# Two ternary weight tiles per step, made ahead of the additions and transposed inside the first product

### Which function is being tuned?

```python
def _ternary(w):
    scale = jnp.maximum(jnp.mean(jnp.abs(w)), 1e-08)
    return jnp.clip(jnp.round(w / scale), -1.0, 1.0)      # value of the forward pass
h = jnp.einsum('bsd,fd->bsf', x, _ternary(W1)) + b1       # W1: 4096 x 1024
h = jax.nn.gelu(h, approximate=False)
out = jnp.einsum('bsf,df->bsd', h, _ternary(W2)) + b2     # W2: 1024 x 4096
...
x = x + _layernorm(ffn(_layernorm(x)))
```

### Which lines change?

The two ternary tiles of step n move on three engines. VectorE makes both ahead of the step's eight additions, where it made one after the second addition and one after the sixth. TensorE transposes them after the third and the fourth block of ffn_inner(n + 1), where it did so after the fourth and the eighth group of ffn_outer(n). ScalarE evicts each right after the gelu of the same block, where it evicted both after the fourth gelu. Loads, buffers and arithmetic stay.

```diff
@@ tensor_program, ffn_inner @@
                 ins.then_inc(s_h, 1)
+                if ic >= 2 and 1 <= n <= 28:
+                    wt_transposes(8 + 2 * (n - 1) + ic - 2)
@@ tensor_program, ffn_outer @@
                     ins.then_inc(s_y, 1)
-                if u % 2 == 1 and n < 28:
-                    wt_transposes(8 + 2 * n + u // 2)
@@ vector_program @@
             c, g_ = n // 4, n % 4
+            if n < 28:
+                ternary(8 + 2 * n)
+                ternary(9 + 2 * n)
             for u in range(4):
...
-                if u % 2 == 0 and n < 28:
-                    ternary(8 + 2 * n + u // 2)
@@ scalar_program @@
                              bias=b1_pp[:, c * 4 + ic:c * 4 + ic + 1]).then_inc(s_hev, 1)
-            if 1 <= n <= 28:
-                wt_evict(8 + 2 * (n - 1))
-                wt_evict(9 + 2 * (n - 1))
+                if ic >= 2 and 1 <= n <= 28:
+                    wt_evict(8 + 2 * (n - 1) + ic - 2)
```

### What did one profiled run look like?

How to read it: one execution, slowest core, us unless ns; L and a number is a source line. 1 busy time by engine, 2 the same in 40 slices (tenths; PEclk the granted TensorE clock), 3 DMA queues, 4 the chain that set the end, 5 groups by cost and what they waited for, 6 DMA issues and landing times.

```text
span 2708.6 us, 33874 instructions; the slowest of 8 cores (2685.5 to 2708.6 us)
## 1 busy us (share of the span) xinstructions
PE 2151.9 (79%) x11650; PEld 1074.6 (40%) x11840; DVE 1136.2 (42%) x1888; ACT 742.1 (27%) x1091; POOL 309.1 (11%) x636
## 2 busy tenths in 40 slices
PE   3997896888888882356757756679999999999996
PEld 2443443333333331233434423344444444444442
DVE  4434854445444565335545445532121212222146
ACT  3554763222222210132131134441111111111122
POOL 4101422000000024311111000010000000000013
PEclk8998997999999996568878977789999999999998
DMA  7545754112112217500000040031111311212014
GB/s 156 100 100 167 245 192 125 55 63 63 55 55 63 70 55 106 73 1 32 9 24 32 16 78 1 1 63 32 32 32 32 63 32 32 46 27 53 32 61 157
DMA packets 98597, 177.92 MB, mean 66 GB/s; under 512 B 31728, under 2 KB 46080, under 8 KB 98432
## 3 DMA queue, kind: packets, MB, share of 16 engines
q0 software_dynamic: 64512, 66.68, 14.4%
q1 hardware_dynamic: 33920, 109.06, 12.4%
HBM read 199.88 MB, written 25.17 MB: 83 GB/s over the span
## 4 chain that ended last, share of the span: by engine, by line
PE 67%; DVE 14%; issue 8%; ACT 4%; POOL 4%; DMA 2%; DVEq 1%; POOLq 0%; ACTq 0%; SPq 0%
PE ps_m L917 15%; PE ps_h L536 8%; PE ps_i5a L899 8%; PE ps_i5b L899 8%; PE ps_qkv L403 6%; PE ps_pj L607 6%; PE ps_y L554 4%; DVE bst L938 4%; DVE wtb L1056 3%; PE ps_om L823 2%; PE ps_o L481 2%; DVE thr L1053 2%; PE ps_w L516 1%; PE ps_s L463 1%; ACT q_fm L1526 1%
## 5 line engine op out<-in xcount | busy, mean ns | idle before, releaser
L1290 DVE SCALAR_TENSOR_TENSOR X<-ps_m,rw_tm,X 128x512 f32<-128x512 f32 x256 | 191.1, 750 | 660.1 <-PE ps_m L917 660.1
L917 PE MATMUL ps_m<-w2b,hm 128*128 128x512 bf16 x2008 | 445.3, 379 | 4.0 <-DVE X L1290 1.9
L917 PEld LDWEIGHTS ps_m<-w2b,hm 128*128 128x128 bf16 x2048 | 200.3, 98 | 244.1 <-issue 3.3
L554 PE MATMUL ps_y<-w2c,hf 128*128 128x512 bf16 x1006 | 231.7, 382 | 20.2 <-DVE X L1082 19.0
L1082 DVE TENSOR_TENSOR X<-X,ps_y 128x512 f32<-128x512 f32 x224 | 148.1, 684 | 223.0 <-PE ps_y L554 223.0
L899 PE MATMUL ps_i5a<-q_fm,w1b 128*128 128x512 bf16 x1003 | 232.6, 382 | 8.9 <-ACT hm L1544 7.6
L899 PE MATMUL ps_i5b<-q_fm,w1b 128*128 128x512 bf16 x1003 | 230.0, 379 | 1.1
L536 PE MATMUL ps_h<-q_fm,w1c 128*128 128x512 bf16 x994 | 226.3, 384 | 1.7 <-issue 0.2
L1544 ACT ACTIVATE hm<-ps_i5a 128x1024 bf16<-128x1024 f32 x64 | 65.5, 1023 | 537.7 <-PE ps_i5a L899 537.7
L607 PE MATMUL ps_pj<-wqkv,n1b 128*128 128x384 bf16 x1024 | 195.7, 345 | 4.9 <-DVE acc L1106 4.9
L403 PE MATMUL ps_qkv<-n_fm,wbuf 128*128 128x512 bf16 x747 | 177.7, 391 | 11.7 <-DVE n_fm L955 6.7
(11 more groups left out here) (303 smaller groups left out, 2328.9 us busy)
## 6 DMA issues: line engine op xcount, KB each, us to landing
wabs<-L_ffn_W SPq DMA_DIRECT2D x64, 512.0 KB, 5.9
tw<-L_ffn_W SPq DMA_DIRECT2D x64, 512.0 KB, 3.7
w1b<-L_ffn_w POOLq DMA_DIRECT2D x8, 2048.0 KB, 13.8
w2b<-L_ffn_w POOLq DMA_DIRECT2D x8, 2048.0 KB, 13.3
xs<-L_attn_x SPq DMA_DIRECT2D x8, 1024.0 KB, 8.4
xin<-L_attn_x POOLq DMA_DIRECT2D x16, 512.0 KB, 8.4
x_sc<-xin POOLq DMA_DIRECT2D x16, 512.0 KB, 5.9
xr<-x_sc SPq DMA_DIRECT2D x16, 512.0 KB, 3.3
```

Of the source, the lines that this page charges most:

```text
L554: ins = t.matmul(ps_y[k % 3][:], hf[n % 2][:, ic * 512 + u * 128:ic * 512 + (u + 1) * 128], w2c[c % 2][:, ic * 1024 + half * 512:ic * 1024 ...
L917: ins = t.matmul(ps_m5[k % 4][:], hm[n % 2][:, ic * 512 + u * 128:ic * 512 + (u + 1) * 128], w2b[:, o + ic * 1024 + half * 512:o + ic * 10 ...
L1290: v.scalar_tensor_tensor(dd, ps_m5[k % 4][:], rw2_tm[:, i * 8 + e:i * 8 + e + 1], dd, ALU.mult, ALU.add).then_inc(s_mev, 1)
```

### How long did it take before?

| | |
|---|---|
| median of 3 runs | 2712.03 us (2707.67 to 2716.97) |
| the profiled execution | 2710.48 us, its slowest core's span 2708.6 us |
| spans of the 8 cores | 2685.5 to 2708.6 us |
| mean granted TensorE clock of the cores | 0.912 to 0.917 |
| busy in the span: TensorE, VectorE, ScalarE | 79%, 42%, 27% |
| the 32 feed-forward steps in the span | about 450 to 1042 us |
| chain that ended last: ps_h L536, ps_y L554, wtb L1056, thr L1053, ps_w L516 | 8%, 4%, 3%, 2%, 1% |

### What did the forecast say?

TensorE was taken to bound the stage, waiting for VectorE. Steps fall from 18.05 to 14.8 to 15.0 us, gaining 28 x 3.05 to 3.25 = 85 to 91 us; with 89, 2712 - 89 = 2623 us, range 2612 to 2638.

### Faster or slower?

The kernel now needs 3.5% less time.

| | before | after |
|---|---|---|
| median | 2714.5 us | 2618.95 us |
| the profiled execution / its slowest core's span | 2710.48 / 2708.6 us | 2621.65 / 2620.1 us |
| spans of the 8 cores | 2685.5 to 2708.6 us | 2591.6 to 2620.1 us |

The ratio is 0.9651, 95% interval [0.9617, 0.9685]: about 95 us faster. Some executions on this chip were disturbed (lower clock, longer time); they count in the two medians of this table, but neither in the ratios nor in the times given for the experiments.

A forecast was written before the change was run, and what follows sets the result against it.

The forecast's parts named there:

- The wait goes entirely: TensorE's transposes of ternary tiles in ffn_outer: the 1.51 us wait for VectorE, twice a step, 85.4 us over the stage, vanishes.
- The tiles are ready in time: VectorE makes both tiles (4.4 us) from about 1 us into ffn_inner; TensorE needs them 5.2 and about 7.4 us in.
- The eviction costs at most 0.1 us a step: In ffn_inner, second transposes wait for ScalarE's eviction of the first tile, ending just as TensorE gets there: at most 0.1 us.
- The clock holds: In the changed stage, TensorE, busy 0.82 of the time before, gets busier but isn't expected to be throttled from clock 1.00.
- The way to slower: Clock falls to 0.80 over the 28 denser steps: 518 us in place of 505, kernel 2725 us; slower by over 0.3%: 0.02.
- what a tile's wait costs: Per ternary tile in ffn_outer: 1.51 us of TensorE waiting; the transposes' own 0.61 us stay, partly hidden by neighbouring products.

### Why was the prediction right?

The prediction was 2623 us, a gain of 89 us; the chip gave 2618.95 us, a gain of about 95. The main cause of the gain is the wait it named: TensorE stood idle before each of 56 blocks of transposes until VectorE had made the ternary tile, which VectorE began only between additions; that cost 1.67 us each time, 56 x 1.67 = 93.5 us.

- **The wait goes entirely: right.** In the transposes' row the idle time fell from 85.4 to 0.0 us. With only VectorE's two tiles moved ahead of the additions, and TensorE's and ScalarE's order left as before, the kernel took 2622 us and a step 14.71 us, the same as with the whole change. With one of the two ternary operations left out of the kernel before, the wait shrank by 52.7 us and the kernel by some 52 us; left out of the changed kernel, it changed nothing (2617.5 us).
- **The tiles are ready in time: right.** The prediction had 4.4 us of ternary work starting about 1 us into ffn_inner, for needs 5.2 and 7.4 us into it. In the trace the tiles are done 3.2 and 5.5 us into it, 2.0 and 1.9 us ahead of their transposes.
- **The eviction costs at most 0.1 us a step: right, and it was close.** The row of the second transposes shows no idle time. The first tile's eviction ended at 630.09 us, 0.31 us before they started. With the evictions back after the fourth gelu, TensorE waited 1.84 us a step for the buffer and started 0.15 us after the eviction's end, and the kernel took 2671 us. So the slack is about 0.16 us. TensorE's and ScalarE's parts together gain nothing that the runs resolve; ScalarE's keeps TensorE's from costing 52 to 55 us.
- **The clock holds: right.** In the profiled execution TensorE was busy 278.4 to 280.0 us of the stretch from 520 to 800 us, where it had been busy 0.82 of the time, and kept a granted clock of 1.00 on every core. The way to slower, a clock of 0.80 in this stage, didn't come.
- **The term that was mis-sized: what a tile's wait costs.** The prediction had the step at 14.8 to 15.0 us; it came out at 14.71. It took the profile's idle time, 1.51 us a tile, as the loss, and added 0.03 to 0.23 us a step for the part of the transposes' 0.61 us that neighbouring products would hide. By start times on one core of the kernel before, 16 products from 628.73 us are issued by 632.19, the transposes start at 633.86 and the next product at 634.30. So the loss is 1.67 us a tile, 0.32 us a step above the idle time, and it lies ahead of the transposes: they themselves cost 0.44 us before as after. 56 x 1.67 = 93.5 us agrees with 28 x (18.05 - 14.71) = 93.5 and with the 95 measured, whose interval is about 9 us wide to either side. The 89 us of the prediction lies inside that interval as well, so the traces show this miss and the times don't.

The Trainium skill ("TensorE: Matmul & The Clock Gate", section "Wait — 56ns, not 53.3ns?") gives 55.6 ns from start to start for products of 128 columns at the full clock and 215.7 ns for 512. This case's trace agrees: eight transposes of 128 columns in 0.44 to 0.45 us, 16 products of 512 in 3.45 us. By that rule alone a step would be 64 x 0.2157 + 16 x 0.0556 = 14.69 us, an estimate from the figures of the Trainium skill; the trace has 14.71.

### What carries over to other kernels?

When one engine waits for a short preparation that another makes between its own queued tasks, first move the preparation ahead of those tasks, to where that engine waits anyway; here VectorE waited 7.61 us a step ahead of its additions, and one such edit, on that engine alone, brought the gain to within what the runs resolve. Count what a wait costs from start to start of the neighbouring instructions, not by the idle time: here 1.67 us against 1.51. And when two uses of a single buffer are moved closer together, move its release with them: left where it was, it took back 52 to 55 of 95 us.

### What did the runs show of the hardware?

Blocks of 8 transposes between 128x512 products started with no gap that the profile shows: 0.45 us for 8, whether they stood in ffn_inner or in ffn_outer. That is 56 ns for a transpose of 128 columns and 216 ns for a product of 512, so switching from products to transposes and back cost nothing measurable beyond their columns.
